# Bilinear interaction on eight cores: the seven input transfers regrouped into four

## What was changed

Seven input transfers become four: x0, w0, then x1 to x3 as one transfer with one semaphore, and w1 to w7 as one. x0 now goes ahead of w0. TensorE and VectorE wait for the joint x transfer at tile 1, and TensorE waits for the joint weights at chunk 1 (`c <= FIRST_WS` with FIRST_WS = 1) and no longer at chunk 2.

```diff
-    FIRST_WS = 2
+    FIRST_WS = 1
...
-        x_loaded = [sem(f"x_loaded{t}") for t in range(TILES)]
+        x_loaded = [sem("x0_loaded"), sem("x_rest_loaded")]
...
-            for n in range(TILES):
-                if n < FIRST_WS:
-                    load_w(n)
-                load_x(n)
+            load_x(0)
+            load_w(0)
+            sp.dma_start(x_sb[:, 1:TILES].rearrange("b t f d -> b t (f d)")[:, :, 0:X_COLS],
+                         x_v[1:TILES, :, 0:X_COLS].rearrange("t b n -> b t n")).then_inc(x_loaded[1], 16)
             sp.dma_start(w_raw[:, FIRST_WS:CHUNKS, :],
                          w[FIRST_WS:CHUNKS, :, :].rearrange("c p n -> p c n")).then_inc(rest_loaded, 16)
...
-                    if c == 0:
+                    if c == 0 and t < 2:
                         pe.wait_ge(x_loaded[t], 16)
...
-                if c == 0:
+                if c == 0 and t < 2:
 
                     dve.wait_ge(x_loaded[t], 16)
```

## What the kernel has to compute

```python
def _L0_rec_ref(feature_emb, bilinear_W):          # (2048, 32, 64), (496, 64, 64)
    i_idx, j_idx = jnp.triu_indices(32, k=1)       # 496 pairs of fields
    v_i = feature_emb[:, i_idx, :]
    v_j = feature_emb[:, j_idx, :]
    proj = jnp.einsum('bpd,pde->bpe', v_i, bilinear_W)
    return proj * v_j                              # (2048, 496, 64)
```

## Where the time went without the edit

| | |
|---|---|
| time, median of 3 runs | 124.29 us (123.91 to 124.42) |
| the profiled execution | 123.96 us |
| its span on the slowest core | 122.6 us |
| read, written by a core | 8.19 MB, 32.51 MB |
| DMA queue's packets, share of 16 engines' span | 91.6% |
| busy: TensorE, VectorE, ScalarE | 78.8, 79.6, 18.2 us |
| loads of x, each 1008 KB, issue to landing | 12.9 us (median of 4) |
| load of w2 to w7, 2976 KB | 25.1 us |
| stores, each 992 KB | 5.9 us (median of 32) |

### One profiled run, no edit

The page is one execution under the profiler, slowest core; times in us unless marked ns, Lnnn a source line. Parts: engine busy times, 40 slices in busy tenths (PEclk is TensorE's granted clock), DMA queues, the critical chain, the costliest instruction groups (busy, mean ns, idle before and its releaser), DMA issues.

```text
span 122.6 us, 1279 instructions; the slowest of 8 cores (120.3 to 122.6 us)
## 1 busy us (share of the span) xinstructions
PE 78.8 (64%) x440; PEld 39.7 (32%) x440; DVE 79.6 (65%) x188; ACT 18.2 (15%) x47; POOL 0.7 (1%) x6
## 2 busy tenths in 40 slices
PE   0002299799898989889899999999998730000000
PEld 0000054344353444535445355464454300000000
DVE  0000028699889999999999999999999980000000
ACT  4000100231230303303033032130330000000000
POOL 2000000000000000000000000000000000000000
PEclk9999999999999999999999999999999996555555
DMA  2999999999999996998899499999997988999995
GB/s 39 285 279 326 321 355 303 327 339 435 386 349 342 360 339 249 414 360 300 337 355 370 189 414 370 337 360 349 350 404 275 409 339 334 368 352 349 355 370 210
DMA packets 6263, 40.78 MB, mean 333 GB/s; under 512 B 624, under 2 KB 624, under 8 KB 6256
## 3 DMA queue, kind: packets, MB, share of 16 engines
q1 hardware_dynamic: 6256, 40.70, 91.6%
HBM read 8.19 MB, written 32.51 MB: 332 GB/s over the span
## 4 chain that ended last, share of the span: by engine, by line
DVE 45%; PE 22%; DMA 10%; issue 3%; ACT 1%; SPq 1%
DVE stage L240 45%; PE slot L206 17%; DMA x_sb<-x 10%; PE turn_bank L192 5%; SPq L129 1%; ACT xT L171 1%; ACT xT L168 1%; SPq L125 0%
## 5 line engine op out<-in xcount | busy, mean ns | idle before, releaser
L240 DVE TENSOR_TENSOR stage<-slot,x_sb 128x448 f32<-128x448 f32 (+12 forms) x188 | 79.6, 501 | 21.0 <-PE slot L206 20.9
L206 PE MATMUL slot<-w_raw,xT 64*128 64x448 f32 (+12 forms) x376 | 69.6, 489 | 7.1 <-DVE stage L240 5.0
L206 PEld LDWEIGHTS slot<-w_raw,xT 64*128 64x128 f32 x376 | 32.9, 190 | 37.5 <-DVE stage L240 17.5
L192 PE MATMUL turn_bank<-ident,x_sb 128*128 128x128 f32 x64 | 11.2, 296 | 13.3 <-DMA x_sb<-x 13.3
L168 ACT COPY xT<-turn_bank 128x256 f32<-128x256 f32 x16 | 6.0, 372 | 72.4 <-PE turn_bank L192 72.4
L192 PEld LDWEIGHTS turn_bank<-ident,x_sb 128*128 128x128 f32 x64 | 6.8, 143 | 21.3 <-issue 16.8
L171 ACT COPY xT<-turn_bank 64x256 f32<-64x256 f32 x16 | 5.8, 364 | 0.2
L170 ACT COPY xT<-turn_bank 64x256 f32<-64x256 f32 x14 | 5.2, 370 | 0.2
L168 ACT ACT_TABLE_LOAD x1 | 1.3, 1283 | 0.7 <-PEq L288 0.7
L155 POOL TENSOR_SCALAR_AFFINE_SELECT ident<-ident 128x128 f32<-128x128 f32 x1 | 0.3, 294 | 0.2 <-POOL ident L153 0.2
L153 POOL MEMSET ident<- 128x128 f32 x1 | 0.2, 205 | 0.3 <-POOLq L288 0.3
## 6 DMA issues: line engine op xcount, KB each, us to landing
out<-stage SPq DMA_DIRECT2D x32, 992.0 KB, 5.9
x_sb<-x SPq DMA_DIRECT2D x4, 1008.0 KB, 12.9
w_raw<-w SPq DMA_DIRECT2D x1, 2976.0 KB, 25.1
w_raw<-w SPq DMA_DIRECT2D x2, 496.0 KB, 6.6
```

The costliest lines, as they stand in the source:

```text
L192: done = nc.tensor.transpose(turn_bank[p % TURN_BANKS][0:n, g, i, :], x_sb[:, t, first:first + 2].rearrange("b m d -> b (m d)")[:, 0:n], i ...
L206: nc.tensor.matmul(slot[number % SLOTS][:, half * BANK:half * BANK + (q - p) * E], stacked[half * D:(half + 1) * D, g, s % 2, :], w_raw[ha ...
L240: done = nc.vector.tensor_tensor(stage[:, s % STAGES, a * E:(a + q - p) * E].rearrange("b (p e) -> b p e", e=E), slot[number % SLOTS][:, h ...
```

## Expected

The prediction took the transfers to bound the kernel from end to end. With 0 for the later start, nothing for the issues saved and about 0.3 us for less overlap, it forecast 124.6 us, range 123.7 to 126.2.

## On the chip

The kernel now needs 0.72% more time.

The changed kernel takes 125.23 us (median of 6 runs, 124.76 to 125.83) against 124.27 us before (123.91 to 124.42): ratio 1.0072, interval 1.0047 to 1.0098. It is slower, by about 0.9 us. The profiled execution took 125.83 us, the longest of the six, with a span of 124.0 us on its slowest core.

A forecast was written before the change was run, and what follows sets the result against it.

The forecast's parts named there:

- within 0.5%: Whole kernel: the changed time lies within 0.5% of the time before; chance 0.54.
- the rival it named: Around 28 to 40 us: one store in flight, DMA idle 1.5 to 2 us, 126.0 us; slower by over 0.5%: 0.34.
- That the transfers bound the kernel: End to end: DMA engines busy 91 to 102% from 8 us on; the same 40.7 MB move.
- The delay of the start: First step: TensorE and VectorE start 4.9 us later, about 18.9 us; first store about 25.5 instead of 20.58.
- the supply of stores would be as good as before: After the first stores: VectorE makes one every 2.6 us, each takes about 3.05; 30 still wait last for earlier stores.
- the shift: Start of the first step: the 4.9 us come out of VectorE's 20 us lead at the end, costing 0.
- The term of 0.3 us for less overlap of loads and stores: Loads overlap stores less, where 385 GB/s was moved against 331 in loads alone; costs about 0.3 us.
- Three issues less are worth nothing: Load queue at the start: three issues of 0.4 to 0.7 us removed, queue already ahead of its data; worth nothing.

## Afterwards

### Why the prediction was right in its time and wrong in its likeliest class

The prediction said 124.6 us, with 123.7 to 126.2 as the range and "within 0.5%" as the likeliest class. The kernel took 125.23 us, 0.72% more than before (0.47 to 0.98%). The range held, but by its width, which reached up to the price of the rival it named: the kernel ended slower by 0.9 us where 0.3 us was forecast, that 0.3 us was put in the wrong place, and the runs point to two things that the sum had at nothing, the late start and the instructions saved.

**The main cause is that x1, which the first step needs, is now part of one transfer with x2 and x3.** With x1 to x3 in three transfers and a wait for each, and everything else of the change kept (x0 ahead of w0, w1 to w7 joint), the kernel took 124.15 us, ratio 0.9992 (0.9969 to 1.0016). With x1 apart and only x2 and x3 joint it took 124.27 us, ratio 0.9999 (0.9973 to 1.0026). Both have a longer program on SyncE too, but that isn't all of it: with x1 to x3 joint, and six waits added that bring SyncE's program and the last instruction fetch back to where they were, the kernel took 124.86 us, ratio 1.0045 (1.0014 to 1.0075). That is about 0.6 us of the 0.8 to 0.9; how the joint transfer costs it is shown only in part.

**That the transfers bound the kernel was right.** The same 40.7 MB move, and a start 5 us later came back as less than 1 us. The first two stores are issued while the loads still move. The third, the first that waits for another store, was issued at 32.4 us before and at 32.9 us after, as means of the cores, though the first store went from 20.9 to 25.9 us. Where the start stayed early, TensorE even waited 1.8 to 3.6 us at about 30 us for the joint weights, and that cost nothing.

**The delay of the start was right in size.** The prediction worked out 4.9 us, to 18.9 us, from bytes moved in order. The eight cores began at 18.5 to 20.3 us, on average 4.9 us later than before (19.3 against 14.4); core 0, from which the numbers were taken, began 5.8 us later, as the queue moved 291 GB/s from 8 to 16 us where 320 was used. The last load landed at about 30 us (29.4 before), where the prediction had 28.

**The step that failed is that the supply of stores would be as good as before, so that the shift counts 0.** The prediction said that the 30 stores that waited last for an earlier store would do so still. In the profiled core of the changed kernel 27 did, and the third to the fifth store of the kernel left only when VectorE was done; over the cores it was three stores on average, 2.6 in a second profile, and none before. A start somewhat later shows a cost clearly: in the kernel before, with nothing but a wait for x3 ahead of its first transposes (start at 20.4 to 21.3 us, third store at 34.4), five or six stores of each core waited last for VectorE, all eight cores had their DMA engines busy 57 to 67% of the time between 32 and 36 us, and the kernel took 125.44 us, ratio 1.0086 (1.0056 to 1.0116). This is the rival that the prediction priced at 126.0 us: real, but the change mostly stays on the near side of the edge. In one profile of it the latest core, at 20.31 us, had 72%, and in the second none was below 90%. So that the supply was thinner is shown, and that it costs the changed kernel its loss is not. Its DMA engines were idle for no longer in all than before (7.5 and 8.1 us against 9.2, means of the cores), and within a profile the late stores don't go with the long spans: the fastest core, at 119.6 us, had two of them and the slowest, at 124.0 us, three.

**The term of 0.3 us for less overlap of loads and stores was put in the wrong place.** From 24 to 32 us 383 GB/s were moved against 385. Nor does the size follow from its own numbers: 4.9 us less overlap at 54 GB/s less would be 0.26 MB, an estimate of 0.8 us. What was lower is the rate of the loads from 8 to 16 us: 291 to 304 GB/s in the cores of the changed kernel, mean 296, against 311 to 320 before, mean 316 (283 to 313 in a second profile of the change, mean 300). But with all x tiles apart, behind the same x0 and w0, the mean was 305 GB/s at no cost in time. With three transfers and one late wait it was 298 to 318 GB/s, mean 310, and the kernel took 124.53 us, ratio 1.0020 (0.9998 to 1.0042). So late start and joint form each seem to carry about half of the loss inside the spans, but these intervals overlap, and the split isn't shown. Why the joint form moved fewer bytes is open as well: loaded behind the end of the kernel, joint took 12.6, 11.4 and 10.8 us, apart 11.7 and 11.7, which tells nothing apart. Joint x2 and x3 with an early start cost nothing that can be measured.

**"Three issues less are worth nothing" overlooked the program's length.** With 76 instructions on SyncE in place of 79 the last 8 KB instruction fetch begins 1.5 to 2.0 us after the end of the last data packet, where it began 0.2 to 1.1 us before it, and the device time rises from 1.3 to 1.8 us above the slowest core's span. Removing waits that were already covered from the kernel before, down to 76, gave the same 1.8 us, and adding such waits to the changed kernel, up to 79, took it back to 1.36. The net effect is smaller than these 0.45 us: the first took 124.55 us, ratio 1.0006 (0.9985 to 1.0027), as its slowest span fell by 0.3 us, and the second 1.0045 where the change itself had 1.0072 and 1.0063. A part of 0.2 to 0.3 us in the loss may be the fetch; the intervals don't prove it. The Trainium skill, "Runtime: NRT & Kernel Launch", section "Instruction fetch mechanics", says that each engine's sequencer fetches its next block of instructions by a DMA queue of its own while it executes the current one, and that crossing into a new block is mostly hidden. The traces agree as far as the fetch begins ahead of the last data's end; behind it 0.45 us more stand outside the span.

**The loss inside the spans sits in the slowest core, not in the mean one.** The mean span of the eight cores was 122.0 us in the changed kernel against 122.1 to 122.2 before; the slowest core's was 123.3 to 123.5 against 122.9 to 123.1. The two cores of a pair moved apart: their spans differed by 1.4 to 1.5 us on average, against 0.8 to 1.0 before. The Trainium skill, "HBM Reference", section "Specifications (TRN2)", says that the two cores of a domain share its bandwidth, which would let one core gain what the other loses. The sums of the profiled pair 0 and 1, 242.9 us before and 243.6 after, agree with that, while their difference grew from 2.3 to 4.4 us. Why the pairs part more was not tried. It isn't the joint x transfer alone: with all x tiles apart the difference was 1.3 us, with only x2 and x3 joint 1.2, both at no cost, and the forced late start left it at 0.8.

### What to carry to other kernels

Join transfers only behind the one that the first step waits for: x2 and x3 joined behind x1 cost nothing, and x1 to x3 joined cost about half a per cent even in a kernel whose queue never runs dry at the start. Where stores must take over from loads, look at the first store that waits for another one, core by core, and not at the first store: here the first could go out 5 us later and the third was only 0.5 us late, but with the first store 1.7 us later still, the third was 2 us late and a hole opened in all eight cores, which the change itself showed in one core of one profile. With eight cores, judge by the slowest core's span and by the device time above it, and look for instruction fetches behind the last data before a difference of half a microsecond is put down to the data path.

### What the runs showed of the hardware that was not expected

The device time stood 1.25 to 1.39 us above the slowest core's span in every execution of every timed kernel with 77 instructions or more on SyncE, and 1.71 to 1.88 us with 76, whether the program was shortened by transfers or by waits. With 77 (x2 and x3 joint) the last fetch began between 0.4 us ahead of the last data packet's end and 1.1 us after it, so one instruction less put it wholly behind.
